# High and low parts for the down products of expert pairs 20 to 29, and their weights split in the first batch

## The chip, the cores and the metric

The kernel runs on one core of a Trainium2 chip. The metric is the device time of one execution in microseconds, the median of several runs. The core has five engines with queues of their own that meet only through semaphores: TensorE (PE, and PEld for its weight loads), VectorE (DVE), ScalarE (ACT), GpSimd (POOL), and SyncE (SP), which issues DMAs here.

## The reference

Eight sequences of 512 tokens with 128 features. The layer adds the product of two branches to its input: a state-space mixer with a short convolution, and a mixture of 64 experts with 8 chosen for each token, to which one shared expert is added. The change lies in the experts:

```python
xn = _layernorm(x, axis=-1)
...
aff = xf @ centroids.T
biased = aff + expert_biases
_, idx = jax.lax.top_k(biased, TOP_K)
w = jax.nn.sigmoid(sel)
w = w / (jnp.sum(w, axis=-1, keepdims=True) + 1e-08)
cw = jnp.zeros((T, E), dtype=x.dtype).at[jnp.arange(T)[:, None], idx].add(w)
h = jax.nn.silu(jnp.einsum('td,edf->etf', xf, W_up))
y = jnp.einsum('etf,efd->etd', h, W_down)
routed = jnp.einsum('etd,te->td', y, cw)
...
x = x + s * g
```

All 64 experts are computed for every token; the weight `cw` is zero for those not chosen.

## The kernel before

**Tiling.** A batch is one sequence of 512 tokens, which are the columns of all matmuls of the experts. Two experts of 64 hidden units make a pair of 128 rows: 32 pairs, and the shared expert as a 33rd of 64 rows. For each pair p three engines follow each other. `up(b, p)` on TensorE makes the hidden values in one of four PSUM banks, as three passes of type float32r (high and low parts of weights and inputs, `mm3`, lines 975 to 977). `activate(b, p)` on ScalarE applies SiLU in place (line 660). `weigh(b, p)` on VectorE multiplies by the routing weights `cwb` into one of seven buffers `prod` in SBUF (line 919). `down(b, p)` on TensorE then adds the pair's output to one bank (line 1131); it is a float32 product, which the trace shows as two matmuls of 128x512.

**Order.** Every engine walks through numbered slots by hand-written tables. At slot p TensorE does `up(b, p + 3)` and those `down` products that `DOWN_SLOT` puts there; pairs 20, 21 and 22 are in slot 24, 23 to 25 in slots 25 to 27, 26 in slot 30, 27 and 28 in slot 31, 29 in slot 32. ScalarE does `activate(b, p)`, VectorE `weigh(b, p)` at step p. Between them a `Mixer` puts the steps of the state-space scan of the same batch and of the entry of the next one.

**What stands beside pairs 20 to 29.** On ScalarE: the gate's `sz` and `btd` copies of the next batch (lines 577, 580), two exponentials with table loads around them (lines 584, 587, 660), the squares of `y` (line 647), and `ygt` (line 638), which TensorE's `outp` (line 1062) multiplies next. On VectorE: the routing of the next batch, from `biased` to `sig` (lines 783 to 818). TensorE transposes `sig` (`cwt`, line 1003), ScalarE copies that to `cws` (line 591), SyncE stores it to DRAM and loads it again, spread over partitions, as `cwb`. `weigh` of pair 0 of the next batch waits for that, and `up` of its pair 3 waits for this `weigh`. On POOL: `yg` (line 514), the RMS factors `sse` and `rs` (lines 520, 523), then the `spread` products of the next batch (line 479), which wait for VectorE's `da_lo`.

**Buffers.** `up(b, p)` waits until the pair four before it has been weighed. `weigh(b, p)` waits (`after_use`) until `down` of the pair seven before it is done. The weights of `down` are loaded once into `dn` in two halves.

Of the kernel before, what the change touches and what calls it, by code (L numbers as in the profile page):

```python
# [11 lines left out]
P = 128  # L12
# [49 lines left out]
def build(nc, x, w_proj, w_out_t, conv_w, rows, w_up, w_down, ws_up, ws_down, cw_rows, out):  # L62
# [17 lines left out]
    with ctx:  # L80
        def sb(name, shape, dt=F32):
            return ctx.enter_context(nc.sbuf_tensor(name, shape, dt))
# [8 lines left out]
        up_hi, up_lo = sb("up_hi", [P, NP + 1, P], F32R), sb("up_lo", [P, NP + 1, P], F32R)  # L91
        dn = sb("dn", [P, NP + 1, D])
        wp_hi, wp_lo = sb("wp_hi", [P, w_proj.shape[1]], F32R), sb("wp_lo", [P, w_proj.shape[1]], F32R)
# [130 lines left out]
        ws_up_landed, ws_down_landed, w_proj_landed = sem("ws_up_landed"), sem("ws_down_landed"), sem("w_proj_landed")  # L224
        s_piece = [sem(f"up_weights_{i}_landed") for i in range(4)]
        s_down = [sem(f"down_weights_{i}_landed") for i in range(2)]
        s_const = sem("constants_made")
        s_split_hi, s_split_lo = sem("weight_high_parts_made"), sem("weight_low_parts_made")
        s_setup = sem("setup_made")
        s_passed = sem("lone_waits_passed")  # L230
# [99 lines left out]
        def after_use(eng, b, p):  # L330

            if p >= DEPTH:
                down_done.wait(eng, b, p - DEPTH)
            else:
                down_done.wait_previous(eng, b, max(q for q in range(NQ) if (q - p) % DEPTH == 0))

# [6 lines left out]
        def dram_at(view, b):  # L343
# [19 lines left out]
        SPLITS = [up_quarter(q) for q in range(4)]  # L363
        HALF = NP // 2

        def split_low(eng, n):
            src, hi, lo = SPLITS[n]
            eng.wait_ge(s_split_hi, 2 + n + 1)
            eng.tensor_tensor(lo, land[n], hi.bitcast(F32), ALU.subtract).then_inc(s_split_lo, 1)

        @block.sync
        def _(sp):
# [70 lines left out]
        def _(pool):  # L443
            for s in (var_ready, rstd_ready, xw_ready, mix_ready, yg_ready, rs_ready, stated_ready,
                      spread_ready):
                s.start(pool)
# [79 lines left out]
            def add_residual(b):  # L526
# [23 lines left out]
        def _(act):  # L550
            for s in (xh_ready, sz_ready, btd_ready, xraw_ready, bt_ready, ct_ready, xc_ready, tap0_done, dt_exp,
                      grown_ready, decay_ready, affexp_ready, cw_kept, ss_ready, ygt_ready,
                      u_read, gate_ready):
                s.start(act)
# [110 lines left out]
            def gate(b):  # L665
# [303 lines left out]
        def _(pe):  # L969
# [132 lines left out]
            def up(b, p):  # L1102

                if p == 0:
                    xh_ready.wait(pe, b)
                    xl_ready.wait(pe, b)
                if p >= len(U_BANK):
                    prod_ready.wait(pe, b, p - len(U_BANK))
                elif p:
                    prod_ready.wait_previous(pe, b, p - len(U_BANK) + NQ)  # L1110
                else:
                    u_read.wait_previous(pe, b)
                n = P if p < NP else F
                if b == 0 and p < NP and p % QUARTER == 0:
                    pe.wait_ge(s_split_lo, 2 + p // QUARTER + 1)
                if p == NP:
                    apart(pe)
                mm3(bank[U_BANK[p % len(U_BANK)]][0:n, :], up_hi[:, p, 0:n], up_lo[:, p, 0:n], at(xh, b), at(xl, b))\
                    .then_inc(u_filled.sem, 1)

            def down(b, p):
                if p == 0:

                    fin_step.wait_previous(pe, b, 0)
                if b == 0 and p == NP:
                    pe.wait_ge(ws_down_landed, 16)
                elif b == 0 and p % HALF == 0:
                    pe.wait_ge(s_down[p // HALF], 16)
                (prod_ready if p < NP else u_read).wait(pe, b, p)
                n = P if p < NP else F  # L1130
                pe.matmul(bank[Y_BANK][:, :], dn[0:n, p, :], prod[0:n, p % DEPTH, :],  # L1131
                          start=(p == 0), stop=(p == NP)).then_inc(down_done.sem, 1)

# [70 lines left out]
```

## Time and profile before

| | before |
|---|---|
| median of 3 runs | 614.86 us (614.41 to 615.16) |
| the profiled execution | 613.96 us, its span 612.2 us |
| TensorE, weight loads | 574.1 us (94%), 382.9 us (63%) |
| VectorE, ScalarE, POOL | 382.7 us (63%), 299.5 us (49%), 213.9 us (35%) |
| granted TensorE clock, mean | 0.998 |

The span is what the profiler recorded of the core; the execution's own time is 1.8 us longer. The shares are means over the span. The eight batches follow each other with little difference, so a stretch of one batch, read closely, stands for the others. The fourth batch, from about 250 to 325 us, is the one read below.

### The profile page before, as it was taken

Reading aid. Unit: us, or ns where it says so; the run is one execution under the profiler, and the core shown is the slowest. Engines: PE = TensorE matmul, PEld = TensorE weight load, DVE = VectorE, ACT = ScalarE, POOL = GpSimd, SP = SyncE. Lnnn points to the kernel's source line nnn. Section 1 sums busy time; section 2 is a strip of 40 time slices with the busy share of each in tenths; the row PEclk is TensorE's granted clock in tenths of the full one; section 3 lists DMA queues with packets and bytes.
Section 4 is the critical chain, followed back from the end, with each engine's and each line's share of the span. In section 5 each row is a group of like instructions: output and inputs, shape, how many; then the busy total and the mean of one; then the engine's idle time right before and its main releaser. Section 6 shows DMA issues by size and latency. Waiting matters only on the chain.

```text
span 612.2 us, 8021 instructions
## 1 busy us (share of the span) xinstructions
PE 574.1 (94%) x2336; PEld 382.9 (63%) x2336; DVE 382.7 (63%) x927; ACT 299.5 (49%) x610; POOL 213.9 (35%) x278
## 2 busy tenths in 40 slices
PE   2389999999999999999999999999999999999996
PEld 2256775666756776656756677567666667566763
DVE  4557756665657738576576666677485774855542
ACT  4545363743638336463536526382364734455331
POOL 2234332444134520443315342245303452062330
PEclk9999999999999999999999999999999999999999
DMA  7254413443154341553215431444415532165310
GB/s 283 93 206 145 148 70 100 172 149 121 70 180 137 117 143 42 192 186 125 96 58 192 178 120 70 150 134 138 147 43 181 177 115 88 49 217 180 114 70 17
DMA packets 35115, 79.80 MB, mean 130 GB/s; under 512 B 3264, under 2 KB 17792, under 8 KB 34816
## 3 DMA queue, kind: packets, MB, share of 16 engines
q1 hardware_dynamic: 34416, 79.05, 37.2%
q8 instruction: 19, 0.31, 0.2%
q10 hardware_dynamic: 656, 0.24, 0.2%
q14 instruction: 24, 0.20, 0.1%
HBM read 76.13 MB, written 3.15 MB: 129 GB/s over the span
## 4 chain that ended last, share of the span: by engine, by line
PE 72%; ACT 14%; issue 7%; DVE 4%; DMA 2%; POOL 0%; POOLq 0%; SPq 0%; PEldq 0%; ACTq 0%; DVEq 0%
PE bank L1131 29%; PE bank L975 10%; PE bank L977 9%; PE bank L976 9%; PE bank L1078 5%; ACT bank L660 3%; ACT decay L629 3%; PE bank L1062 2%; PE bank L1082 2%; ACT L660 2%; ACT L623 2%; DVE xc L833 2%; ACT xraw L599 2%; PE bank L1041 1%; PE bank L1087 1%
## 5 line engine op out<-in xcount | busy, mean ns | idle before, releaser
L1131 PE MATMUL bank<-prod,dn 128*128 128x512 f32 x528 | 257.7, 593 | 0.0
L919 DVE TENSOR_TENSOR prod<-bank,cwb 128x512 f32<-128x512 f32 x256 | 171.0, 682 | 104.7 <-ACT bank L660 78.8
L660 ACT ACTIVATE bank<-bank 128x512 f32<-128x512 f32 x256 | 142.9, 582 | 57.2 <-PE bank L977 56.9
L975 PE MATMUL bank<-xl,up_hi 128*128 128x512 f32 (+1 forms) x264 | 147.8, 560 | 4.5 <-DVE prod L919 4.5
L1131 PEld LDWEIGHTS bank<-prod,dn 128*128 128x128 f32 x528 | 97.9, 189 | 56.1 <-issue 39.8
L977 PE MATMUL bank<-xh,up_hi 128*128 128x512 f32 (+1 forms) x264 | 105.4, 399 | 0.0
L976 PE MATMUL bank<-xh,up_lo 128*128 128x512 f32 (+1 forms) x264 | 104.9, 398 | 0.0
L491 POOL TENSOR_TENSOR mix<-decay,smask 128x512 f32<-128x512 f32 x32 | 42.1, 1316 | 137.8 <-DVE smask L856 137.8
L479 POOL TENSOR_TENSOR spread_hi<-upper,da_hi 128x512 fp32r<-128x512 f32 x32 | 39.7, 1241 | 133.5 <-DVE da_lo L775 106.0
L975 PEld LDWEIGHTS bank<-xl,up_hi 128*128 128x128 f32 (+1 forms) x264 | 50.2, 190 | 37.5 <-issue 24.2
L976 PEld LDWEIGHTS bank<-xh,up_lo 128*128 128x128 f32 (+1 forms) x264 | 50.3, 191 | 23.9 <-issue 20.6
L977 PEld LDWEIGHTS bank<-xh,up_hi 128*128 128x128 f32 (+1 forms) x264 | 49.8, 189 | 12.1
L833 DVE SCALAR_TENSOR_TENSOR xc<-xraw,conv_sb,xc 128x512 f32<-128x512 f32 x48 | 51.5, 1086 | 9.3 <-ACT xc L603 9.0
L514 POOL TENSOR_TENSOR yg<-y,sz 128x256 f32<-128x256 f32 x32 | 23.3, 728 | 68.7 <-DVE y L887 54.8
L577 ACT ACTIVATE sz<-bank 128x256 f32<-128x256 f32 x32 | 12.3, 385 | 58.7 <-PE bank L977 58.7
L1078 PEld LDWEIGHTS bank<-xdt,mix 128*128 128x128 f32 x256 | 32.3, 192 | 9.2 <-issue 7.7
L479 POOL TENSOR_TENSOR spread_lo<-upper,da_lo 128x512 fp32r<-128x512 f32 x32 | 36.8, 1150 | 0.0
L647 ACT ACTIVATE yint<-y 128x256 f32<-128x256 f32 x32 | 13.1, 411 | 44.1 <-DVE y L890 33.0
L1078 PE MATMUL bank<-xdt,mix 128*128 128x64 f32 x256 | 32.9, 271 | 0.0
L638 ACT ACTIVATE ygt<-bank 128x256 f32<-128x256 f32 x32 | 12.2, 380 | 32.1 <-PE bank L1054 32.1
L1062 PEld LDWEIGHTS bank<-w_out_sb,ygt 128*128 128x128 f32 x128 | 19.3, 191 | 12.2 <-issue 11.5
L530 POOL TENSOR_TENSOR S<-S,x_res 128x512 f32<-128x512 f32 x8 | 10.3, 1292 | 36.5 <-DVE S L927 36.5
(129 smaller groups left out, 716.8 us busy)
## 6 DMA issues: line engine op xcount, KB each, us to landing
cwb<-cw_rows SPq DMA_DIRECT2D x128, 512.0 KB, 4.3
x_tok<-x SPq DMA_DIRECT2D x8, 256.0 KB, 2.8
dn<-w_down SPq DMA_DIRECT2D x2, 1024.0 KB, 11.3
x_res<-x SPq DMA_DIRECT2D x8, 256.0 KB, 2.8
out<-S SPq DMA_DIRECT2D x8, 256.0 KB, 4.5
landing<-w_up SPq DMA_DIRECT2D x2, 512.0 KB, 8.9
cw_rows<-cws SPq DMA_DIRECT2D x16, 64.0 KB, 2.1
prod<-w_up SPq DMA_DIRECT2D x1, 512.0 KB, 6.2
```

The costliest lines, as they stand in the source:

```text
L479: pool.tensor_tensor(spread[:, j % 2, :, :], upper[:, :].unsqueeze(1).to_broadcast([P, H, P]), part[:, j, :].bitcast(F32).unsqueeze(2).to_ ...
L491: pool.tensor_tensor(mix[:, q, :, :], decay[:, j, :, :], smask[:, q, :].unsqueeze(1).to_broadcast([P, H, P]), ALU.mult).then_inc(mix_ready ...
L514: pool.tensor_tensor(yg[:, q, :], y[:, q, :], half(sz, b)[:, j, :], ALU.mult).then_inc(yg_ready.sem, 1)
L660: act.activation(hid[:, :], hid[:, :], ACT.Silu).then_inc(u_read.sem, 1)
L833: dve.scalar_tensor_tensor(xc[:, g, :], xraw[:, g, k:k + T], conv_sb[:, g, k:k + 1], xc[:, g, :], ALU.mult, ALU.add).then_inc(tap_done[g]. ...
L919: dve.tensor_tensor(prod[:, p % DEPTH, :], bank[U_BANK[p % len(U_BANK)]][:, :], cwb[:, i % BLOCKS, p % 2, :], ALU.mult)\
L975: pe.matmul(out_, lhs_hi, rhs_lo, start=start, stop=False)
L976: pe.matmul(out_, lhs_lo, rhs_hi, start=False, stop=False)
L977: return pe.matmul(out_, lhs_hi, rhs_hi, start=False, stop=stop)
L1062: last = pe.matmul(bank_of("outp", j)[:, 0:D], ygt[:, q, g * P:(g + 1) * P], w_out_sb[:, g, :], start=(g == 0), stop=(g == G - 1))
L1078: last = pe.matmul(ps[:, h * HP:(h + 1) * HP], mix[:, q, h, :], xdt[:, q, h * HP:(h + 1) * HP], start=True, stop=True)
L1131: pe.matmul(bank[Y_BANK][:, :], dn[0:n, p, :], prod[0:n, p % DEPTH, :], start=(p == 0), stop=(p == NP)).then_inc(down_done.sem, 1)
```

## The change

Ten pairs in a row, 20 to 29 (`SPLIT_PAIRS`), get the same three-pass product for `down` that `up` has. After `weigh`, ScalarE copies `prod` to a float32r tile `ph` (its high part), POOL subtracts that from `prod` into `pl` (the low part), and `down` is three float32r passes with weights `dn_hi` and `dn_lo`. Five buffers each of `ph` and `pl`; a `prod` buffer of such a pair is free once `low_ready` tells that the subtraction is done. ScalarE's copy of pair p - 1 stands after `activate(b, p)`, POOL's subtraction at the head of step p. `DOWN_SLOT` and the other tables stay. The weights of the ten pairs are moved to the end of `w_down`, land in a tile of their own and are split in the first batch: the high part by ScalarE at slot 4, the low part by POOL at slot 9. The other 22 pairs' weights land in two pieces of 11.

```diff
+SPLIT_PAIRS = list(range(20, 30))
...
+        ph, pl = sb("ph", [P, PARTS, T], F32R), sb("pl", [P, PARTS, T], F32R)
...
+            q = p - DEPTH if p >= DEPTH else max(q for q in range(NQ) if (q - p) % DEPTH == 0)
+            done, k = (low_ready, SPLIT_PAIRS.index(q)) if q in SPLIT_PAIRS else (down_done, q)
...
+            def low(b, p):
+
+                k = SPLIT_PAIRS.index(p)
+                high_ready.wait(pool, b, k)
+                after_parts_use(pool, b, k)
+                pool.tensor_tensor(pl[:, k % PARTS, :], prod[:, p % DEPTH, :], ph[:, k % PARTS, :].bitcast(F32),
+                                   ALU.subtract).then_inc(low_ready.sem, 1)
...
             def experts(b, mixer):
                 for p in range(NQ + 1):
+                    if p - 1 in SPLIT_PAIRS:
+                        low(b, p - 1)
...
+            def high(b, p):
+
+                k = SPLIT_PAIRS.index(p)
+                prod_ready.wait(act, b, p)
+                after_parts_use(act, b, k)
+                act.activation(ph[:, k % PARTS, :], prod[:, p % DEPTH, :], ACT.Copy).then_inc(high_ready.sem, 1)
+
             def experts(b, mixer):
                 for p in range(NQ):
                     if p:
                         activate(b, p)
+                    if p - 1 in SPLIT_PAIRS:
+                        high(b, p - 1)
...
+                if p in SPLIT_PAIRS:
+                    k = SPLIT_PAIRS.index(p)
+                    if b == 0 and k == 0:
+                        wait_split(pe, POOL_SPLITS[0])
+                    high_ready.wait(pe, b, k)
+                    low_ready.wait(pe, b, k)
+                    mm3(bank[Y_BANK][:, :], dn_hi[:, k, :], dn_lo[:, k, :], ph[:, k % PARTS, :], pl[:, k % PARTS, :],
+                        start=(p == 0), stop=(p == NP)).then_inc(down_done.sem, 1)
```

On ScalarE, from the SiLU of pair 23 (into `bank6`) to the copy `ygt` of chunk 2, before:

```order
L660 ACTIVATE bank6<-bank6 128x512
L584 ACT_TABLE_LOAD
L584 ACTIVATE dtu<-dtv 128x16
L587 ACTIVATE sig<-btd 128x256
L660 ACT_TABLE_LOAD
L660 ACTIVATE bank3<-bank3 128x512
L647 ACTIVATE yint,ss<-y 128x256
L638 ACTIVATE ygt<-bank2 128x256
```

and now, with the copies of pairs 22 and 23 (`ph`):

```order
L706 ACTIVATE bank6<-bank6 128x512
L722 ACTIVATE ph<-prod 128x512
L630 ACT_TABLE_LOAD
L630 ACTIVATE dtu<-dtv 128x16
L633 ACTIVATE sig<-btd 128x256
L706 ACT_TABLE_LOAD
L706 ACTIVATE bank3<-bank3 128x512
L722 ACTIVATE ph<-prod 128x512
L693 ACTIVATE yint,ss<-y 128x256
L684 ACTIVATE ygt<-bank2 128x256
```

Two copies more stand ahead of `ygt`, each behind the SiLU of the next pair. Further on, from `ygt` of chunk 3 to the SiLU of pair 31, ScalarE had before:

```order
L638 ACTIVATE ygt<-bank1 128x256
L660 ACTIVATE bank6<-bank6 128x512
L660 ACTIVATE bank3<-bank3 128x512
L660 ACTIVATE bank4<-bank4 128x512
L660 ACTIVATE bank5<-bank5 128x512
L591 ACTIVATE cws<-bank2 128x256
L660 ACTIVATE bank6<-bank6 128x512
```

and has now:

```order
L684 ACTIVATE ygt<-bank1 128x256
L706 ACTIVATE bank6<-bank6 128x512
L722 ACTIVATE ph<-prod 128x512
L706 ACTIVATE bank3<-bank3 128x512
L722 ACTIVATE ph<-prod 128x512
L706 ACTIVATE bank4<-bank4 128x512
L722 ACTIVATE ph<-prod 128x512
L706 ACTIVATE bank5<-bank5 128x512
L722 ACTIVATE ph<-prod 128x512
L637 ACTIVATE cws<-bank2 128x256
L706 ACTIVATE bank6<-bank6 128x512
```

The copies of pairs 26 to 29 alternate with the SiLUs of pairs 27 to 30, and `cws` stands behind the last of them. POOL, from `yg` of chunk 2 to the first `spread` of the next batch, before:

```order
L514 TENSOR_TENSOR yg<-y,sz 128x256
L520 TENSOR_SCALAR sse<-ss 128x1
L523 TENSOR_TENSOR rs<-sse,minus_half 128x1
L514 TENSOR_TENSOR yg<-y,sz 128x256
L520 TENSOR_SCALAR sse<-ss 128x1
L523 TENSOR_TENSOR rs<-sse,minus_half 128x1
L479 TENSOR_TENSOR spread_hi<-upper,da_hi 128x512
```

and now, with the ten subtractions (`pl`):

```order
L544 TENSOR_TENSOR yg<-y,sz 128x256
L568 TENSOR_TENSOR pl<-prod,ph 128x512
L550 TENSOR_SCALAR sse<-ss 128x1
L553 TENSOR_TENSOR rs<-sse,minus_half 128x1
L568 TENSOR_TENSOR pl<-prod,ph 128x512 x2
L544 TENSOR_TENSOR yg<-y,sz 128x256
L568 TENSOR_TENSOR pl<-prod,ph 128x512
L550 TENSOR_SCALAR sse<-ss 128x1
L553 TENSOR_TENSOR rs<-sse,minus_half 128x1
L568 TENSOR_TENSOR pl<-prod,ph 128x512 x6
L509 TENSOR_TENSOR spread_hi<-upper,da_hi 128x512
```

Four subtractions stand among chunk 3's steps, and six in a row between them and the `spread` products.

## Rows read from the trace of the kernel before

**Rows 1.** The page: busy time by engine, and the chain that ended last

```profile
PE 574.1 (94%) x2336; PEld 382.9 (63%) x2336; DVE 382.7 (63%) x927; ACT 299.5 (49%) x610; POOL 213.9 (35%) x278
...
PE 72%; ACT 14%; issue 7%; DVE 4%; DMA 2%; POOL 0%; POOLq 0%; SPq 0%; PEldq 0%; ACTq 0%; DVEq 0%
```

**Rows 2.** The chain in order of time, fourth batch: start us, us, what

```profile
304.84 2.58 PE bank L1131 x6
307.41 0.44 PE bank L1062 x4
307.86 0.23 PE bank L975
...
309.41 0.22 PE bank L1054 x2
...
314.25 0.28 PE bank L1003 x2
...
323.27 0.43 PE bank L975
```

**Rows 3.** Busy time by stretch: PE, PEld, DVE, ACT, POOL, clock, DMA share, GB/s

```profile
299.00:306.20 7.20, 7.20 (x38) 5.81 (x38) 5.30 (x23) 6.94 (x17) 0.76 (x2) 1.00 0.33 119
309.00:316.00 7.00, 7.00 (x28) 4.10 (x27) 5.70 (x13) 3.81 (x8) 0.00 (x0) 1.00 0.01 2
```

**Rows 4.** ScalarE's timeline, first and fourth batch: start, us, instruction [idle before, releaser]

```profile
44.35 0.63 ACT L615 ACTIVATE xc<-xc 128x512 f32<-128x512 f32 x1 [1.63 <-DVE xc L833]
...
299.02 0.38 ACT L577 ACTIVATE sz<-bank 128x256 f32<-128x256 f32 x1 [2.06 <-PE bank L977]
...
305.87 0.37 ACT L638 ACTIVATE ygt<-bank 128x256 f32<-128x256 f32 x1
...
309.66 0.38 ACT L638 ACTIVATE ygt<-bank 128x256 f32<-128x256 f32 x1 [2.45 <-PE bank L1054]
309.94 1.57 ACT L660 ACTIVATE bank<-bank 128x512 f32<-128x512 f32 x3
...
314.57 0.38 ACT L591 ACTIVATE cws<-bank 128x256 f32<-128x256 f32 x1 [2.08 <-PE bank L1003]
```

**Rows 5.** VectorE's timeline, fourth batch

```profile
310.57 0.69 DVE L919 TENSOR_TENSOR prod<-bank,cwb 128x512 f32<-128x512 f32 x1 [0.86 <-ACT bank L660]
...
311.76 0.42 DVE L809 TENSOR_TENSOR sig<-sig,replaced 128x256 f32<-128x256 f32 x1
...
313.15 0.16 DVE L814 TENSOR_SCALAR wsum<-wsum 128x4 f32<-128x4 f32 x1
...
313.56 0.43 DVE L818 TENSOR_TENSOR sig<-sig,wrec 128x256 f32<-128x256 f32 x1
...
322.01 1.29 DVE L919 TENSOR_TENSOR prod<-bank,cwb 128x512 f32<-128x512 f32 x2 [2.56 <-DMA cwb<-cw_rows]
```

**Rows 6.** POOL's timeline, fourth batch

```profile
319.53 1.04 POOL L479 TENSOR_TENSOR spread_hi<-upper,da_hi 128x512 fp32r<-128x512 f32 x1 [12.55 <-DVE da_lo L775]
```

**Rows 7.** The timelines of VectorE and POOL, start and first batch

```profile
8.47 1.11 DVE L729 TENSOR_SCALAR x_tok<-x_tok,mv,rstd 128x128 f32<-128x128 f32 x4 [1.69 <-POOL rstd L469]
...
42.96 4.25 DVE L833 SCALAR_TENSOR_TENSOR xc<-xraw,conv_sb,xc 128x512 f32<-128x512 f32 x3
...
64.63 2.44 DVE L729 TENSOR_SCALAR x_tok<-x_tok,mv,rstd 128x128 f32<-128x128 f32 x4
64.86 1.28 POOL L491 TENSOR_TENSOR mix<-decay,smask 128x512 f32<-128x512 f32 x1 [2.35 <-DVE smask L856]
```

**Rows 8.** Groups by line and shape: busy us, mean ns | idle before

```profile
L660 ACT ACTIVATE bank<-bank 128x512 f32<-128x512 f32 x256 | 142.9, 582 | 57.2 <-PE bank L977 56.9
...
L565 ACT ACTIVATE up_hi<-landing 128x1024 fp32r<-128x1024 f32 x2 | 2.1, 1040 | 0.0
...
L530 POOL TENSOR_TENSOR S<-S,x_res 128x512 f32<-128x512 f32 x8 | 10.3, 1292 | 36.5 <-DVE S L927 36.5
```

**Rows 9.** One tile's instructions, `xc`: ns min/median/max, first and last start

```profile
L833 DVE SCALAR_TENSOR_TENSOR xc<-xraw,conv_sb,xc x48: 736/1050/1524, 38.8 to 552.8; 128x512 f32<-128x512 f32 x48
```

More of the change, by code:

```diff
@@ L91, in build @@
         up_hi, up_lo = sb("up_hi", [P, NP + 1, P], F32R), sb("up_lo", [P, NP + 1, P], F32R)
-        dn = sb("dn", [P, NP + 1, D])
+        NS = len(SPLIT_PAIRS)
+        WHOLE_PAIRS = [p for p in range(NP + 1) if p not in SPLIT_PAIRS]
+        dn_hi, dn_lo = sb("dn_hi", [P, NS, D], F32R), sb("dn_lo", [P, NS, D], F32R)
+        dn = sb("dn", [P, len(WHOLE_PAIRS), D])
         wp_hi, wp_lo = sb("wp_hi", [P, w_proj.shape[1]], F32R), sb("wp_lo", [P, w_proj.shape[1]], F32R)
@@ L224, in build @@
         ws_up_landed, ws_down_landed, w_proj_landed = sem("ws_up_landed"), sem("ws_down_landed"), sem("w_proj_landed")
-        s_piece = [sem(f"up_weights_{i}_landed") for i in range(4)]
-        s_down = [sem(f"down_weights_{i}_landed") for i in range(2)]
+        s_piece = [sem(f"split_weights_{i}_landed") for i in range(5)]
+        s_whole = [sem(f"whole_down_weights_{i}_landed") for i in range(2)]
         s_const = sem("constants_made")
         s_split_hi, s_split_lo = sem("weight_high_parts_made"), sem("weight_low_parts_made")
+        s_split_lo_pool = sem("weight_low_parts_made_by_pool")
         s_setup = sem("setup_made")
@@ L330, in after_use, with after_parts_use @@
         def after_use(eng, b, p):
+            q = p - DEPTH if p >= DEPTH else max(q for q in range(NQ) if (q - p) % DEPTH == 0)
+            done, k = (low_ready, SPLIT_PAIRS.index(q)) if q in SPLIT_PAIRS else (down_done, q)
             if p >= DEPTH:
-                down_done.wait(eng, b, p - DEPTH)
+                done.wait(eng, b, k)
             else:
-                down_done.wait_previous(eng, b, max(q for q in range(NQ) if (q - p) % DEPTH == 0))
+                done.wait_previous(eng, b, k)
+        def after_parts_use(eng, b, k):
+            if k >= PARTS:
+                down_done.wait(eng, b, SPLIT_PAIRS[k - PARTS])
+            else:
+                down_done.wait_previous(eng, b, SPLIT_PAIRS[max(m for m in range(NS) if (m - k) % PARTS == 0)])
         def first(b):
@@ L363, in build @@
         SPLITS = [up_quarter(q) for q in range(4)]
-        HALF = NP // 2
+        SPLITS += [(w_down[:, (NP - NS) * D:], dn_hi[:, :, :].rearrange("p a t -> p (a t)"),
+                    dn_lo[:, :, :].rearrange("p a t -> p (a t)"))]
+        POOL_SPLITS = [4]
+        HALF_WHOLE = (NP - NS) // 2
         def split_low(eng, n):
@@ L368, in split_low, with wait_split @@
             eng.wait_ge(s_split_hi, 2 + n + 1)
-            eng.tensor_tensor(lo, land[n], hi.bitcast(F32), ALU.subtract).then_inc(s_split_lo, 1)
+            eng.tensor_tensor(lo, land[n], hi.bitcast(F32), ALU.subtract)\
+                .then_inc(s_split_lo_pool if n in POOL_SPLITS else s_split_lo, 1)
+        def wait_split(eng, n):
+            if n in POOL_SPLITS:
+                eng.wait_ge(s_split_lo_pool, POOL_SPLITS.index(n) + 1)
+            else:
+                eng.wait_ge(s_split_lo, 2 + n + 1)
         @block.sync
@@ L425, in _, with land_whole @@
             sp.dma_start(land_proj, w_proj).then_inc(w_proj_landed, 16)
-            def land_down(i):
-                sp.dma_start(dn[:, i * HALF:(i + 1) * HALF, :].rearrange("p a t -> p (a t)"),
-                             w_down[:, i * HALF * D:(i + 1) * HALF * D]).then_inc(s_down[i], 16)
+            def land_whole(i):
+                pairs = slice(i * HALF_WHOLE, (i + 1) * HALF_WHOLE)
+                sp.dma_start(dn[:, pairs, :].rearrange("p a t -> p (a t)"),
+                             w_down[:, i * HALF_WHOLE * D:(i + 1) * HALF_WHOLE * D]).then_inc(s_whole[i], 16)
             for n, (src, hi, lo) in enumerate(SPLITS):
-                if n == 3:
-                    land_down(0)
+                if n >= 3:
+                    land_whole(n - 3)
                 sp.dma_start(land[n], src).then_inc(s_piece[n], 16)
-            land_down(1)
             load(1)
@@ L542, in _, with splits_left @@
             mixer.advance(LAST)
-            for b in range(NB - 1):
+            def splits_left():
+                for n, slot in zip(POOL_SPLITS, LOWS_LATER):
+                    yield slot
+                    split_low(pool, n)
+            experts(0, Mixer(merge(scan(0), enter(1), splits_left())))
+            for b in range(1, NB - 1):
                 experts(b, Mixer(merge(scan(b), enter(b + 1))))
@@ L697, in _, with splits_left @@
             mixer.advance(LAST)
+            def splits_left():
+                for n, slot in zip(POOL_SPLITS, HIGHS_LATER):
+                    yield slot
+                    split_high(n, SPLITS[n][0], SPLITS[n][1])
             activate(0, 0)
             act.wait_ge(s_split_lo, 2 + 3)
-            experts(0, Mixer(merge(scan(0), enter(1))))
+            experts(0, Mixer(merge(scan(0), enter(1), splits_left())))
             for b in range(1, NB - 1):
@@ L1124, in down @@
                     fin_step.wait_previous(pe, b, 0)
[L1125 to L1132, printed above, removed]
+                if p in SPLIT_PAIRS:
[6 more added lines that the diff above has]
+                        start=(p == 0), stop=(p == NP)).then_inc(down_done.sem, 1)
+                else:
+                    k = WHOLE_PAIRS.index(p)
+                    if b == 0 and p == NP:
+                        pe.wait_ge(ws_down_landed, 16)
+                    elif b == 0 and k % HALF_WHOLE == 0:
+                        pe.wait_ge(s_whole[k // HALF_WHOLE], 16)
+                    (prod_ready if p < NP else u_read).wait(pe, b, p)
+                    n = P if p < NP else F
+                    pe.matmul(bank[Y_BANK][:, :], dn[0:n, k, :], prod[0:n, p % DEPTH, :],
+                              start=(p == 0), stop=(p == NP)).then_inc(down_done.sem, 1)
             def gate(b):
@@ L1184 @@
     row = np.concatenate([a["L0_ffn_expert_biases"], a["L0_attn_dt_bias"], a["L0_attn_A_log"]])
+    down_order = [p for p in range(E // 2) if p not in SPLIT_PAIRS] + SPLIT_PAIRS
     arrays = {
```

20 lines of the change are left out of this document (11 added, 9 removed).

## The prediction

> **What bounds the kernel now.** I read the page first: TensorE is busy for 94% of the span and carries 72% of the chain that ended last, ScalarE 14% [rows 1]. So the first reading is "TensorE-bound", and shorter TensorE work should pay one for one. The chain in order of time for the fourth batch [rows 2] bears that out piece by piece: from 304.84 to 323.27 it is all TensorE. Batches 1 to 7 look alike, so one batch is worked through and counted seven times; the eighth has no next batch to prepare and is treated apart.
>
> The second reading is how far the others are behind. ScalarE is busy for 6.94 of the 7.20 us from 299.0 to 306.2 [rows 3] and waits for TensorE again only before 309.66 [rows 4]. VectorE then works without a gap through the routing chain, whose last step, L818, ends at 313.56 + 0.43 = 313.99 [rows 5]; TensorE's transposes of it (`cwt`, L1003) start at 314.25 [rows 2]. From there a long way round begins: `cws` on ScalarE at 314.57 [rows 4], the store and the spreading DMAs, and `weigh` of pair 0 of the next batch at 322.01, 7.44 us after `cws`, for which VectorE waited 2.56 us [rows 5]. `up` of pair 3 of the next batch needs that `weigh`, which ends some 0.69 us on, at 322.70; TensorE comes to it at 323.27 [rows 2]. **The slack of this second path is 0.57 us a batch**, and that is the number that decides here: a gain after `cwt` is worth at most 0.57 us, and a later L818 or `cws` beyond that is paid in full.
>
> **What is removed.** Three whole products take 2.58 us [rows 2], so 0.86 us each. A split product is three passes of the kind that `up` uses, 0.23 us each [rows 2], 0.69 us. That is 0.17 us each, ten in a batch, 80 in all: 13.6 us if everything else keeps up.
>
> **ScalarE's copies, before `outp` of chunk 2.** Each copy of 128x512 is bounded by half of the 128x1024 copy, 0.52 us, and by a SiLU of 128x512 from PSUM, 0.58 us [rows 8]; I take 0.55, and 0.52 from start to start. The copy of pair 20 falls into the gap of 2.06 us before 299.02 [rows 4]. Those of pairs 21, 22 and 23 stand before `ygt` of chunk 2, in the stretch without gaps. They cost 1.56, of which some 0.25 fills the little waits there: `ygt` moves from 305.87 to about 307.2 and ends at 307.55. TensorE, with three split products from 304.84, is done at 306.91 and then waits for it: `outp` of chunk 2 starts at about 307.6 where it was 307.41. **So the first three products' gain, 0.5 us, is lost at once.** `up` 28 (0.69) and `down` 23 (0.69) follow, and the transposes of chunk 3's `yg` stand at 307.6 + 0.44 + 0.69 + 0.69 = 309.42, where they were 309.41 [rows 2].
>
> **VectorE's routing chain.** ScalarE's `ygt` of chunk 3 waits for these transposes, the SiLU of pair 27 follows at 309.94 [rows 4], `weigh` 27 after it at 310.57, and from there VectorE has no gap worth naming to L818 [rows 5]. None of these starts earlier than before. What TensorE saves on pairs 23 to 25 it spends waiting at `cwt`, since that waits for L818.
>
> **The copies ahead of `cws`.** In the new order ScalarE does the copy of pair 29 before `cws`. That copy waits for `weigh` 29, which VectorE runs right after L818. So `cws` starts 0.69 + 0.55 after L818's end, at 315.25 with a little for the signals; before it was 314.57. That is 0.68 us later against a slack of 0.57: **0.1 us a batch**. What the products of pairs 26 to 29 give TensorE (0.68 us) ends as a wait before `up` 3, since `weigh` 0 is late.
>
> **POOL's subtractions against VectorE.** A subtraction of 128x512 with two inputs in SBUF is nearest to the residual's addition, 1.29 us [rows 8]; ten make 13 us. POOL's longest idle stretch of the batch, 12.55 us [rows 6], has room for most of them, but they can't start before their copies are made, so from about 309 to 316 us POOL runs one after the other. From 309 to 316 it did nothing before [rows 3]. The trace shows what POOL and VectorE do to each other when both work in SBUF: three `scalar_tensor_tensor` of the taps took 4.25 us together while POOL made its spreads [rows 7], against 0.74 us for the quickest one [rows 9]; four `tensor_scalar` of `x_tok` took 2.44 us while POOL multiplied, and 1.11 us at the start with POOL idle [rows 7]. I read that as one engine starting when the other's instruction ends. In the routing chain L809 and L818 are products of two SBUF operands and L814 is a `tensor_scalar` [rows 5]; L806, L811 and L816 have one input, and `weigh` takes one of its two from PSUM; these I take to be left alone. L809 then waits between 0 and 1.29 us, say 0.6. POOL's next subtraction starts behind it, and L811 and `weigh` 28 take 0.95 of it, so L814 waits 0.3. L818 comes 0.2 after the next one has started, unless the copy of pair 28, which needs `weigh` 28, is not there yet and POOL stands idle: between 0 and 1.1, say 0.3. **I take 1.2 us a batch.** The ends are 0 (each finds POOL between two instructions) and 2.7 (all three at their worst, which would have to come together); the forecast's own range goes from 0.6 to 2.2. VectorE delays L743 and L783 in the same way around 302, but there 0.6 us of slack before `up` 28 takes it.
>
> The page "GPSIMD Engine Reference" of the Trainium skill (section "Key points") says that POOL shares its SBUF interfaces with VectorE, with contention for VectorE instructions in a two-port mode or with two SBUF inputs. The trace agrees for both kinds, with the rows just named; it is the rule that speaks against this change. Without it the sum would be that of the first rival, 613.9; with it, the forecast's.
>
> **What is hidden.** The first batch's extra weight split is one ScalarE copy of 128x1280 (1.3 us by the 128x1024 row [rows 8]), beside a wait of 1.63 us [rows 4], and one POOL subtraction of some 2.5 x 1.29 = 3.2 us, with 2.35 us of idle before its multiplication at 64.86 alone [rows 7]; uncovered it would cost up to 1 us, once. The bytes loaded are the same. `weigh` now frees a `prod` buffer at the subtraction, earlier than at the product. The five `ph`/`pl` buffers are free when the copy of pair 25 comes, since `down` 20 is done by then.
>
> **The sum.** Seven batches at 0.1 + 1.2 = 1.3 us: +9.1. The eighth has no routing chain and no `cws`; there the ten products' 1.7 us should come through: -1.7. On the profiled execution's 613.96 us that gives 621.4. The median of the runs, 614.86, is 0.90 above that execution: **622.3 us**.
>
> **The rivals.**
> **Cheap collisions:** L809, L814 and L818 find POOL between two subtractions, or so small an instruction as L814 (128x4) isn't held. Then 7 x 0.1 - 1.7 = -1.0: 613.9, spread 612 to 616. For it: nothing in the trace shows so small an operation beside POOL. Against: POOL has no gaps in this stretch by the replay above.
> **TensorE keeps its gain** (the other side): the place is `outp` of chunk 2 and `cwt`. If the copies sink into ScalarE's gaps, so that `ygt` ends by 306.9, and L818 comes earlier by what TensorE saves ahead of it, the whole 13.6 us or a good part comes through: 601.3 to 611. It decides from the point where `cwt` starts over 0.6 us earlier against `up` 3 of its batch. For it: the 94% and the chain. Against: ScalarE's stretch without gaps, and `cws` behind the copy of pair 29.
> **POOL becomes the bound:** if each subtraction and VectorE's instructions beside it wait for each other, a subtraction costs up to 1.29 + 0.66 us and the last ones reach TensorE late; about 2 us more a batch, 14 us: 636. Against: `down` 29 comes some 2.9 us after L818, about when its low part is due.
>
> **How the numbers follow.** Forecast (0.6 to 2.2 in the collision term: 618 to 629) 0.60; cheap collisions 0.17; TensorE keeps its gain 0.15; POOL the bound 0.08. Of the cheap collisions I count 0.06 as faster and 0.11 as within 0.2%; 0.2% is about what a measurement of this kernel can tell from no change. Faster 0.15 + 0.06 = 0.21, same 0.11, slower 0.60 + 0.08 = 0.68. The range 611 to 629 leaves out most of the last two cases, 0.20.
>
> **What would show it.** In the new profile: split passes of 0.23 us; a TensorE wait before `outp` (for `ygt`) and before `up` of pair 3 (for `prod`); `cws` some 1.25 us after L818's end; L809, L814 or L818 longer than 0.42, 0.16 and 0.42 us; a batch longer by some 1.3 us. If L809 to L818 keep their lengths, the collision term is wrong; if `cwt` starts earlier in its batch, the ScalarE step is.

## The result and the profile after

| | before | after |
|---|---|---|
| median of 5 runs beside each other | 614.49 us (613.24 to 615.16) | 621.72 us (620.56 to 623.79) |
| the profiled execution, its span | 613.96, 612.2 us | 620.56, 618.8 us |

The ratio is 1.0124, with a 95% interval of 1.0096 to 1.0151: 7.2 us slower. The page of the changed kernel, busy times, the chain that ended last, and some groups by line (they answer to [rows 1, 8]):

```profile
PE 565.8 (91%) x2416; PEld 396.1 (64%) x2416; DVE 392.3 (63%) x927; ACT 342.9 (55%) x691; POOL 320.7 (52%) x359
...
PE 48%; ACT 20%; issue 10%; DMA 9%; DVE 9%; POOL 1%; SPq 1%; ACTq 1%; POOLq 0%; DVEq 0%
...
L1035 PE MATMUL bank<-xl,up_hi 128*128 128x512 f32 (+1 forms) x264 | 139.4, 528 | 17.4 <-DVE prod L979 17.4
L568 POOL TENSOR_TENSOR pl<-prod,ph 128x512 fp32r<-128x512 f32 x80 | 104.9, 1324 | 32.6 <-ACT ph L722 32.0
...
L722 ACT ACTIVATE ph<-prod 128x512 fp32r<-128x512 f32 x80 | 50.0, 625 | 12.1 <-DVE prod L979 12.1
```

TensorE is busy for 8.3 us less and carries 48% of the chain instead of 72%. Its first pass of `up` (L1035, before L975) now waits 17.4 us in all for `weigh`, where it was 4.5. DMAs went from 2% to 9% of the chain: the way from `cws` to `weigh` 0, which had slack before, now sets the end of a batch. The chain in order of time, fourth batch, start us, us, what (answers to [rows 2]):

```profile
311.59 0.28 ACT ygt L684
311.87 0.14 issue
312.01 0.68 PE bank L1122 x4
...
313.39 0.23 PE bank L1035
313.62 0.23 PE bank L1036
313.85 0.23 PE bank L1037
314.08 0.23 PE bank L1114 x2
...
315.25 0.69 DVE prod L979
315.94 0.47 DVE sig L866
316.43 0.99 DVE sig L869
...
319.16 0.69 DVE prod L979
320.02 0.40 issue
320.42 0.37 ACT cws L637
320.81 0.53 SPq L424
321.38 2.10 DMA cw_rows<-cws
323.50 4.09 DMA cwb<-cw_rows
327.67 0.70 DVE prod L979
328.42 0.51 PE bank L1035
```

`outp` of chunk 2 (L1122) waits for `ygt`; the split product of pair 23 (three passes, 313.39 to 314.08) comes ahead of the transposes of chunk 3 (L1114). Then the routing chain runs, then `weigh` 29 (319.16), the copy of pair 29, `cws`, the two DMA steps, `weigh` 0, and `up` 3. VectorE's timeline of this stretch (answers to [rows 5]):

```profile
316.43 0.98 DVE L869 TENSOR_TENSOR sig<-sig,replaced 128x256 f32<-128x256 f32 x1
...
317.78 0.68 DVE L979 TENSOR_TENSOR prod<-bank,cwb 128x512 f32<-128x512 f32 x1
318.38 0.20 DVE L874 TENSOR_SCALAR wsum<-wsum 128x4 f32<-128x4 f32 x1
...
318.82 0.42 DVE L878 TENSOR_TENSOR sig<-sig,wrec 128x256 f32<-128x256 f32 x1
```

ScalarE's (answers to [rows 4]):

```profile
318.49 0.63 ACT L722 ACTIVATE ph<-prod 128x512 fp32r<-128x512 f32 x1 [1.22 <-DVE prod L979]
...
319.88 0.63 ACT L722 ACTIVATE ph<-prod 128x512 fp32r<-128x512 f32 x1 [0.27 <-DVE prod L979]
320.42 0.36 ACT L637 ACTIVATE cws<-bank 128x256 f32<-128x256 f32 x1
```

and POOL's (answers to [rows 3, 6]):

```profile
313.31 5.24 POOL L568 TENSOR_TENSOR pl<-prod,ph 128x512 fp32r<-128x512 f32 x4
319.20 2.69 POOL L568 TENSOR_TENSOR pl<-prod,ph 128x512 fp32r<-128x512 f32 x2 [0.65 <-ACT ph L722]
```

L869 (before L809) takes 0.98 us instead of 0.42, inside POOL's row of four subtractions, which ends at 318.55. L874 (before L814) takes 0.20 instead of 0.16. L878 (before L818) keeps its 0.42: it falls into POOL's gap from 318.55 to 319.20, which is there because POOL waits for the copy of pair 28, and that for `weigh` 28. `cws` starts at 320.42, 1.18 us after L878's end at 319.24; before it was 0.58.

**Where the 6.6 us between the two spans are.** A batch is taken from the start of its `up` 3 to that of the next one. Batches 2 to 7 are given as a mean; the eighth runs to the end of the span. The medians are those of all runs of a kernel, the other columns are read from its profiled execution.

| kernel | median of runs | first `up` 3 at | batch 1 | 2 to 7, each | batch 8 |
|---|---|---|---|---|---|
| before | 614.49 | 33.57 | 73.20 | 72.14 | 72.62 |
| after | 621.72 | 33.64 | 75.01 | 73.15 | 71.27 |
| `cws` first | 617.85 | 34.28 | 74.00 | 72.76 | 71.25 |
| no subtractions | 617.79 | 35.43 | 73.43 | 72.63 | 71.01 |
| no copies | 633.54 | 35.53 | 75.23 | 74.48 | 71.01 |
| products alone | 609.04 | 36.83 | 72.87 | 71.03 | 71.02 |
| pairs 24 to 29 | 620.20 | 33.88 | 74.69 | 72.89 | 71.89 |
| pairs 24 to 29, `cws` first | 617.10 | 34.23 | 74.38 | 72.36 | 71.91 |
| pairs 10 to 19 | 620.05 | 34.59 | 77.52 | 72.58 | 71.70 |
| pairs 8 to 19 | 635.79 | 33.35 | 80.51 | 74.46 | 73.27 |
| pairs 15 to 20 | 607.93 | 35.81 | 72.62 | 71.34 | 71.66 |
| pairs 16 to 19 | 610.12 | 33.94 | 72.95 | 71.60 | 71.98 |
| pairs 13 to 20 | 609.16 | 34.29 | 72.93 | 71.44 | 71.66 |

After minus before: start +0.07, batch 1 +1.81, six batches at +1.01 (6.06), batch 8 -1.35; together 6.6 us. The path over `cws` sets each of the six batches: `up` 3 starts 0.75 us after `weigh` 0 in every one, where it was 0.91 to 1.42 us before. The kernel before took 614.5 to 614.9 us in the runs beside the experiments, and the ratios below are against those.

### The profile page after: what moved, and what is told of

The parts are those of the page before. It is cut to its first block, busy times and chain, and to the rows that moved or that the text cites. A ratio compares the mean times of both kernels' runs of the same rounds, so it can differ in the third digit from the quotient of the medians.

```text
span 618.8 us, 8586 instructions
## 1 busy us (share of the span) xinstructions
PE 565.8 (91%) x2416; PEld 396.1 (64%) x2416; DVE 392.3 (63%) x927; ACT 342.9 (55%) x691; POOL 320.7 (52%) x359
## 4 chain that ended last, share of the span: by engine, by line
PE 48%; ACT 20%; issue 10%; DMA 9%; DVE 9%; POOL 1%; SPq 1%; ACTq 1%; POOLq 0%; DVEq 0%
PE bank L1201 16%; PE bank L1035 7%; PE bank L1037 6%; PE bank L1036 6%; DMA cwb<-cw_rows 5%; ACT bank L706 5%; PE bank L1138 4%; DVE prod L979 3%; ACT L706 3%; DMA cw_rows<-cws 3%; ACT decay L675 2%; ACT ph L722 2%; ACT L669 1%; DVE xc L893 1%; PE bank L1122 1%
## 5 line engine op out<-in xcount | busy, mean ns | idle before, releaser
L1201 PE MATMUL bank<-prod,dn 128*128 128x512 f32 (+1 forms) x368 | 181.3, 594 | 0.0
L706 ACT ACTIVATE bank<-bank 128x512 f32<-128x512 f32 x256 | 145.6, 584 | 42.2 <-PE bank L1037 41.8
L1035 PE MATMUL bank<-xl,up_hi 128*128 128x512 f32 (+1 forms) x264 | 139.4, 528 | 17.4 <-DVE prod L979 17.4
L568 POOL TENSOR_TENSOR pl<-prod,ph 128x512 fp32r<-128x512 f32 x80 | 104.9, 1324 | 32.6 <-ACT ph L722 32.0
L1201 PEld LDWEIGHTS bank<-prod,dn 128*128 128x128 f32 (+1 forms) x368 | 68.7, 188 | 37.6 <-issue 24.1
L1035 PEld LDWEIGHTS bank<-xl,up_hi 128*128 128x128 f32 (+1 forms) x264 | 50.2, 190 | 49.3 <-issue 25.3
L722 ACT ACTIVATE ph<-prod 128x512 fp32r<-128x512 f32 x80 | 50.0, 625 | 12.1 <-DVE prod L979 12.1
L1035 PE MATMUL bank<-pl,dn_hi 128*128 128x512 f32 x80 | 32.8, 411 | 0.0
```

Source lines behind the costliest of these rows:

```text
L568: pool.tensor_tensor(pl[:, k % PARTS, :], prod[:, p % DEPTH, :], ph[:, k % PARTS, :].bitcast(F32), ALU.subtract).then_inc(low_ready.sem, 1)
L706: act.activation(hid[:, :], hid[:, :], ACT.Silu).then_inc(u_read.sem, 1)
L722: act.activation(ph[:, k % PARTS, :], prod[:, p % DEPTH, :], ACT.Copy).then_inc(high_ready.sem, 1)
L1035: pe.matmul(out_, lhs_hi, rhs_lo, start=start, stop=False)
L1201: pe.matmul(bank[Y_BANK][:, :], dn[0:n, k, :], prod[0:n, p % DEPTH, :], start=(p == 0), stop=(p == NP)).then_inc(down_done.sem, 1)
```

## The experiments

All edits are against the changed kernel. The first six take the ten pairs' delays apart.

**The copy of pair 29 behind `cws`.**

```diff
+                    late = p - 1 == SPLIT_PAIRS[-1]
-                    if p - 1 in SPLIT_PAIRS:
+                    if p - 1 in SPLIT_PAIRS and not late:
                         high(b, p - 1)
...
                     mixer.advance(p)
+                    if late:
+                        high(b, p - 1)
```

> The whole change, but ScalarE does the copy of pair 29 behind cws instead of ahead of it. Theory (the path cws, DMA, weigh 0, up 3 sets the batch, and the copy stands on it): cws starts about 0.4 us after L818's end instead of 1.18, the batch gets 0.6 us shorter, seven times, 621.7 becomes about 617.5. Rival (the products wait for POOL's low parts, or the lower granted clock is what costs): no change, 621.7, or slower, since the last low part comes 0.8 us later.

617.85 us, ratio 1.0051 (1.0032 to 1.0070). ScalarE's timeline, fourth batch:

```profile
318.50 0.39 ACT L637 ACTIVATE cws<-bank 128x256 f32<-128x256 f32 x1 [0.23 <-PE bank L1066]
318.78 0.62 ACT L722 ACTIVATE ph<-prod 128x512 fp32r<-128x512 f32 x1
```

`sig` ended at 317.90 here, so `cws` is back at 0.60 us behind it: the position in ScalarE's queue is what held it. A batch is 0.39 us shorter, of the 0.6 expected. `cws` comes 0.58 us earlier, but the way from it to `weigh` 0 took 7.53 us on the mean of six batches instead of 7.35; single batches of either kernel lie between 7.00 and 7.77. The median fell by 3.9 us, close to the forecast, the profiled execution by 2.7. Of these 2.7, 1.0 are batch 1, which goes with the granted clock at its start (last section), so the 3.9 are not all the price of this one position.

**POOL's subtractions left out.**

```diff
-                    if p - 1 in SPLIT_PAIRS:
-                        low(b, p - 1)
...
+            pool.memset(pl[:, :, :].bitcast(F32), 0.0).then_inc(s_parts, 1)
...
                     high_ready.wait(pe, b, k)
-                    low_ready.wait(pe, b, k)
```

> Leaves out POOL's subtractions (the low parts are zero all the time); copies and three-pass products stay. Theory (POOL's subtraction keeps L809 waiting, 0.55 us a batch in the changed kernel's trace): L809 is back at 0.42 us, the batch 0.55 us shorter, 617.9. Rival (TensorE waits for the low parts): well below that, 612 or less. Rival (ScalarE's copies alone cost it): no change, 621.7.

617.79 us, ratio 1.0055 (1.0037 to 1.0073). VectorE's timeline, fourth batch:

```profile
315.59 0.42 DVE L869 TENSOR_TENSOR sig<-sig,replaced 128x256 f32<-128x256 f32 x1
```

The multiplication is back at 0.42 us, `cws` comes 0.60 us earlier after `up` 3, and a batch is 0.52 us shorter. The delay ahead of it stays: `weigh` 27 comes 59.87 us after `up` 3 as in the changed kernel, and 59.50 before. So the subtractions cost 0.5 us a batch by this one instruction, and nothing upstream. The total meets the expected 617.9 partly by luck: the start is 1.8 us later than in the changed kernel, by the memset (see the last section), and batch 1 is 1.6 us shorter.

**ScalarE's copies left out.**

```diff
-                    if p - 1 in SPLIT_PAIRS:
-                        high(b, p - 1)
...
-                high_ready.wait(pool, b, k)
+                prod_ready.wait(pool, b, p)
...
+            pool.memset(ph[:, :, :].bitcast(F32), 0.0).then_inc(s_parts, 1)
```

> Leaves out ScalarE's copies (the high parts are zero, POOL subtracts zero from prod as soon as it is weighed); subtractions and three-pass products stay. Theory (the copies delay ygt of chunk 2, and cws): outp of chunk 2 follows its down products at once, cws follows cwt at once, the batch is 1.6 us shorter than with the change, about 71.4 us: 608 to 611, with L809 still held. Rival (POOL against VectorE is the main cost): 617 or more.

633.54 us, ratio 1.0297 (1.0259 to 1.0335): a miss of over 20 us. VectorE's timeline and then POOL's, fourth batch:

```profile
314.50 1.51 DVE L863 TENSOR_TENSOR replaced<-replaced,biased 128x256 f32<-128x256 f32 x1
...
320.68 1.33 DVE L871 TENSOR_TENSOR sig<-sig,replaced 128x256 f32<-128x256 f32 x1
...
323.39 1.32 DVE L880 TENSOR_TENSOR sig<-sig,wrec 128x256 f32<-128x256 f32 x1
```

```profile
314.39 1.35 POOL L571 TENSOR_TENSOR pl<-prod,ph 128x512 fp32r<-128x512 f32 x1
...
316.69 5.04 POOL L571 TENSOR_TENSOR pl<-prod,ph 128x512 fp32r<-128x512 f32 x4
323.15 1.28 POOL L571 TENSOR_TENSOR pl<-prod,ph 128x512 fp32r<-128x512 f32 x1 [1.41 <-DVE prod L981]
```

The first half of the theory held: `ygt` of chunk 2 is back at 55.20 us after `up` 3 (55.17 before, 56.48 with the change). But three multiplications of 0.42 us now take 1.3 to 1.5, all on the path. The first holds `weigh` 24 up, and `up` 28 waits 0.54 us for that. Two of them show how they are held: POOL's subtractions end at 315.74 and 324.43, VectorE's instructions that began just behind their start end at 316.01 and 324.71, 0.3 us later. In these runs an instruction with two SBUF operands that begins while POOL subtracts ends 0.3 us after that subtraction: each of the three does so in seven batches here, and L869 in seven of the changed kernel. `weigh`, which has one operand in PSUM, keeps 0.68 us beside POOL in the changed kernel (317.78). The Trainium skill, "GPSIMD Engine Reference", section "Key points", names two SBUF inputs as a case of contention with POOL; these rows agree. What follows for the changed kernel: the copies, which wait for `weigh`, hold POOL back, and so only one of the multiplications is hit there.

**The products alone** (no copies, no subtractions).

```diff
-                    high_ready.wait(pe, b, k)
-                    low_ready.wait(pe, b, k)
+                    prod_ready.wait(pe, b, p)
...
+            pool.memset(ph[:, :, :].bitcast(F32), 0.0).then_inc(s_parts, 1)
+            pool.memset(pl[:, :, :].bitcast(F32), 0.0).then_inc(s_parts, 1)
```

> Leaves out copies and subtractions (high and low parts zero); only the three-pass products stay, and they wait for weigh as before. Theory (0.17 us a product reaches the end, but for what the path through cws and the DMAs keeps): the batch 1.2 us shorter than before the change, the last one 1.7: about 604. Rival (all of it reaches the end): 614.5 - 13.6 = 600.9. Rival (a split product isn't quicker on the path than a whole one): 614.

609.04 us, ratio 0.9910 (0.9887 to 0.9934), 5 us above what was expected. 3.3 us are the two memsets at the start. The rest is in the batches: 72.14 - 71.03 = 1.11 us each are gained, not the 1.72 of ten products. `cws` starts 62.87 us after `up` 3, 0.63 earlier than before: that is what the four products ahead of chunk 3's transposes (pairs 20 to 23) give. Those of pairs 24 and 25 lie beside the routing chain, which doesn't wait for them. What the products beside and after the chain give beyond the slack ends as a wait before the next `up` 3, which now starts 0.75 to 0.89 us after `weigh` 0. So with the parts for nothing, pairs 20 to 29 would still have paid no more than 0.33 (batch 1) + 6 x 1.11 + 1.60 = 8.6 us of the 13.6.

**Pairs 24 to 29.**

```diff
-SPLIT_PAIRS = list(range(20, 30))
+SPLIT_PAIRS = list(range(24, 30))
```

> Only pairs 24 to 29 are split, so no copy stands ahead of ygt of chunk 2; the rest as in the change. Theory (the copies of 21 to 23 put outp of chunk 2, and with it weigh 27, 0.4 us later in each batch): weigh 27 is back at 59.5 us after up 3 (59.87 with the change), the batch 0.35 to 0.4 us shorter than with the change, the last batch gains 1.0 instead of 1.35: about 619.3. Rival (those copies cost nothing that ends on the path): 622, by what the last batch lacks.

620.20 us, ratio 1.0088 (1.0073 to 1.0104). `weigh` 27 is back at 59.49 us after `up` 3: without the copies of pairs 21 to 23 ahead of `ygt`, nothing upstream is late. The collision (0.97 us) and the late `cws` stay. A batch is 0.26 us shorter than with the change, of the 0.35 to 0.4 expected; `cws` comes 0.39 us earlier, the way from it to `weigh` 0 took 0.14 longer.

**Pairs 24 to 29, and `cws` first.** Both edits above together.

```diff
-SPLIT_PAIRS = list(range(20, 30))
+SPLIT_PAIRS = list(range(24, 30))
...
+                    if late:
+                        high(b, p - 1)
```

> Pairs 24 to 29 alone are split, and the copy of pair 29 stands behind cws: the two ScalarE delays are taken out together, the collision of VectorE's sig multiplication (0.55 us) stays. Theory (delays add along one path, cwt to cws to weigh of pair 0 to up 3, and only what exceeds its slack of 0.57 us is paid): sig ends 63.5 us after up 3 as with pairs 24 to 29, cws starts 0.6 behind it at 64.07, weigh of pair 0 about 7.5 later at 71.6, the next up 3 at 72.3 against 72.1 before; last batch -0.7: 614 to 616, best 614.9, the time of the kernel before. Rival (what each change saved alone simply adds: 3.9 and 1.5 us off 621.7): 616.3 or above. A second rival: with ScalarE's late copy gone, POOL's next subtraction meets another multiplication of the chain, sig ends later than 63.6, and the time stays near 618.

617.10 us, ratio 1.0050 (1.0031 to 1.0069). Batches 2 to 7 went as the theory of one path has it: `sig` ends 63.51 us after `up` 3, `cws` starts at 64.10, `weigh` 0 at 71.49, and a batch takes 72.36 us (expected 72.3). The total missed by 2.2 us, and came out nearer to the rival's 616.3: batch 1 is 1.18 us longer than before and the start 0.66 later, which the expectation had at nothing. The two aren't told apart. By the batches the savings alone, simply added, give 73.15 - 0.39 - 0.26 = 72.50 us, 0.14 above what was measured, and single batches differ by more (72.24 to 72.77). The second rival is out: `sig` didn't end later than 63.6.

The other five ask whether the place decides: the same change on pairs that lie ahead of the routing chain.

**Pairs 10 to 19.**

```diff
-SPLIT_PAIRS = list(range(20, 30))
+SPLIT_PAIRS = list(range(10, 20))
```

> The same change for pairs 10 to 19 instead of 20 to 29. Theory (it is the place that costs, not the splitting: there ScalarE waits for TensorE 1 to 6 us at a time, POOL for VectorE, and no routing chain, ygt or cws of the next batch stands behind them): all of slots 20 to 35 comes 1.7 us earlier in each batch, 13.6 us in all: 601 to 604. Rival (POOL beside VectorE costs wherever it stands, here before x_tok and the mix products): 610 to 616. Rival (the product that follows its weigh more closely waits for its low part): over 616.

620.05 us, ratio 1.0079 (1.0062 to 1.0095): a miss of 16 us. **Pairs 8 to 19** went worse:

```diff
-SPLIT_PAIRS = list(range(20, 30))
+SPLIT_PAIRS = list(range(8, 20))
```

> The change for the twelve pairs 8 to 19. Theory: 0.17 us a batch and pair more than with pairs 10 to 19, 2.7 us less: 598.5 to 601.5. Rival (pairs 8 and 9 run into ScalarE's four SiLUs in a row and the first mix products): the same as with ten pairs, or slower.

635.79 us, ratio 1.0347 (1.0331 to 1.0362). The chain that ended last, first of the pairs 10 to 19, then of 8 to 19:

```profile
PE 50%; issue 14%; ACT 13%; POOL 12%; DVE 6%; DMA 3%; POOLq 0%; ACTq 0%; DVEq 0%; SPq 0%
```

```profile
PE 48%; POOL 15%; issue 14%; ACT 12%; DVE 7%; DMA 2%; POOLq 0%; ACTq 0%; DVEq 0%; SPq 0%
```

POOL, at 1% in the changed kernel, is a bound here. POOL's timeline of the pairs 10 to 19 shows why:

```profile
285.73 2.52 POOL L568 TENSOR_TENSOR pl<-prod,ph 128x512 fp32r<-128x512 f32 x2
288.21 1.28 POOL L521 TENSOR_TENSOR mix<-decay,smask 128x512 f32<-128x512 f32 x1
```

`mix` of the third chunk, which the scan waits for, stands behind two subtractions, 31.2 us after `up` 3 (257.00). Before it was at 30.2 us. The next kernel, with pairs 15 to 20, has it at 30.2 us too, after an idle stretch:

```profile
281.48 1.28 POOL L521 TENSOR_TENSOR mix<-decay,smask 128x512 f32<-128x512 f32 x1 [2.34 <-DVE smask L916]
```

With pairs 10 to 19 this is the smaller part of the loss, though: batches 2 to 7 are 0.44 us longer than before, batch 1 is 4.32 longer. There POOL's split of the weights, which the change does once, stands just ahead of the first subtraction, and the third `mix` comes 36.2 us after `up` 3:

```profile
57.91 2.94 POOL L391 TENSOR_TENSOR dn_lo<-landing_dn,dn_hi 128x1280 fp32r<-128x1280 f32 x1
```

No run has these pairs without that split in batch 1. With pairs 8 to 19 both parts are large: batch 1 is 7.31 us longer, the six others 2.32 each.

**Pairs 15 to 20.**

```diff
-SPLIT_PAIRS = list(range(20, 30))
+SPLIT_PAIRS = list(range(15, 21))
```

> Six pairs, 15 to 20. Theory (TensorE's 0.17 us a product comes through where the copies fall in ScalarE's waits, the subtractions in POOL's wait of 6.7 us before the last mix product, and all lies ahead of the transposes of chunk 3): the batch 1.0 us shorter than before, 8.2 us in all: 606 to 608. Rival (POOL's queue holds back state_d and mix as with pairs 10 to 19): 612 or more.

607.93 us, ratio 0.9895 (0.9878 to 0.9913): faster than both kernels, as expected. A batch is 0.80 us shorter than before, of 6 x 0.17 = 1.02. (The profiled execution took 609.87 us; its start came 2.2 us later than before.) VectorE's timeline has the routing chain undisturbed, and ScalarE's has no copy ahead of `cws`, which comes 0.59 us after `sig`:

```profile
311.12 0.43 DVE L869 TENSOR_TENSOR sig<-sig,replaced 128x256 f32<-128x256 f32 x1
...
312.92 0.43 DVE L878 TENSOR_TENSOR sig<-sig,wrec 128x256 f32<-128x256 f32 x1
```

```profile
313.94 0.38 ACT L637 ACTIVATE cws<-bank 128x256 f32<-128x256 f32 x1 [2.09 <-PE bank L1063]
```

**Fewer and more around them**, pairs 16 to 19 and pairs 13 to 20.

```diff
-SPLIT_PAIRS = list(range(20, 30))
+SPLIT_PAIRS = list(range(16, 20))
```

> Four pairs, 16 to 19. Theory: 0.68 us a batch, 5.4 us in all: 609. Rival (a subtraction costs its place in POOL's queue whatever pair it is): 613 or more.

```diff
-SPLIT_PAIRS = list(range(20, 30))
+SPLIT_PAIRS = list(range(13, 21))
```

> Eight pairs, 13 to 20. Theory, if POOL's queue still has room: 1.36 us a batch, 10.9 us in all: 603.6. Rival (pairs 13 and 14 stand ahead of chunk 1's steps on POOL, and x_tok's tensor_scalars on VectorE wait for them): no better than with six pairs.

610.12 us, ratio 0.9923 (0.9908 to 0.9937), and 609.16 us, ratio 0.9913 (0.9897 to 0.9930). Four pairs gain 0.54 us a batch of 0.68, six 0.80, eight 0.70: the seventh and eighth pair gain nothing, as the rival had it (the theory of 603.6 us is out). Which of POOL's steps they delay wasn't taken apart.

## Why the prediction was right, and where its terms were off

**The whole.** Predicted 622.3 us and slower; measured 621.72. The mechanism it chose decided: TensorE's gain ends as waits, the path from `sig` over `cws` to `weigh` 0 sets the batch. Against the profiled execution it forecast +7.4 us; 6.6 came. Two terms of a batch were off, in opposite directions (over seven batches 2.6 us too little upstream, 4.2 us too much in the collisions), so the closeness of the sum is in part luck.

**Products.** Three passes of 0.23 us (313.39 to 314.08) against 0.86: 0.17 saved each, as worked out. The eighth batch gave 1.35 us of the 1.7 it was to give.

**Upstream of the routing chain: forecast 0.0, measured 0.37 us.** `ygt` of chunk 2 ended 1.31 us later, as forecast (305.87 to 307.2). But the transposes of chunk 3's `yg` came 58.70 us after `up` 3 (314.08 less 255.38), where it was 58.33 (309.41 less 251.08). The step that failed is the one that let the four matmuls of `outp` keep the 0.44 us which the chain had for them before [rows 2]. TensorE's timeline before has them at 0.61 us, of which 0.16 lay beside the end of the product ahead (which ended at 307.41):

```profile
307.25 0.61 PE L1062 MATMUL bank<-w_out_sb,ygt 128*128 128x128 f32 x4
```

After a wait there is nothing to lie beside, and the chain has them at 0.68 us (312.01); they also started 0.11 later than reckoned. The wait itself was smaller than forecast, 0.2 us a batch for `ygt` instead of 0.7 (307.6 less 306.91). Without the subtractions it is 0.8. TensorE's waits by what ended them (us in all, times, the longest), first of the changed kernel, then without subtractions:

```profile
PE bank L1122 <- ACT ygt L684: 1.2, 7, 0.2
```

```profile
PE bank L1122 <- ACT ygt L684: 5.4, 7, 0.8
```

With the subtractions POOL holds the small `dtv` of 128x16 (L800, before L740), which takes 0.91 us instead of 0.17. `weigh` 23 comes some 0.7 us later for that, `up` 27 waits 0.33 us for it, and TensorE reaches `outp` later. This costs nothing on the path, since `ygt` comes no later for it.

**Collisions: forecast 1.2 us, measured 0.60.** L809 was put at 0.6 and took 0.56 more. L814, put at 0.3, took 0.04 more, and L818, put at 0.3, nothing. The prediction had named the case for L818 (POOL idle because the copy of pair 28 isn't there) and gave it too little weight; the run without copies shows that the pacing by the copies does it, since without them L818's multiplication takes 1.32 us.

**`cws`: forecast 0.68 us later behind L818's end, measured 0.60** (1.18 less 0.58). Moving the one copy gave that back (0.60 behind `sig`).

**The slack of 0.57 us: 0.54 was absorbed.** `cws` came 65.05 - 63.50 = 1.55 us later in its batch (0.37 + 0.60 + 0.60 = 1.57) and the next `up` 3 1.01 later. It came out close, but one batch was a thin base for it: the way from `cws` to `weigh` 0 took 7.21 to 7.72 us in the six batches before. In place of 0.0 + 1.2 + 0.1 = 1.3 a batch the sum is 0.37 + 0.60 + 0.60 - 0.54 = 1.03.

**Batch 1: put at nothing above the others, measured 0.80 more than they lost.** The clock of its first microseconds (last section) goes with it; that it is the cause wasn't tried. The split of the weights, which the prediction held to be hidden, is not the cause: POOL works on the low part from 56.54 to 59.49, the second `mix` behind it comes 2.5 us later than before, but the third only 0.54 later (31.83 against 31.29 us after `up` 3), as much as the first had been ahead of the split (20.23 against 19.69).

**The rivals.** The cheap collisions are out as a whole, since a batch is 0.52 us shorter without subtractions; for two of the three instructions they came true, as L818 found POOL idle and L814 met only the last 0.17 us of a subtraction. TensorE keeping its gain is out with the parts made as here: of 13.6 us, 1.35 reached the end, in the eighth batch. With the parts for nothing up to 8.6 us come through, a good part, as this rival had it. POOL as the bound is out here, as four subtractions in a row take 5.24 us, 1.31 each, unslowed; with pairs 8 to 19 it came true, in another way than the rival had it: steps that others wait for stand behind the subtractions.

## What to carry to other kernels

Before work is put on engines with idle time, look at what stands behind it in their queues: here one copy ahead of `cws` cost 0.39 us in each batch, of 1.01 lost, and the same split on six pairs that lie between the scan's steps on POOL and the routing chain on VectorE ended at 607.93 us. A path with 0.57 us of slack caps what a shorter TensorE can give after it branches, and takes over as soon as it is made later. To leave out a step is no clean way to price it where that step also paces another engine: leaving out the copies cost 12 us.

## What the runs showed of the hardware

**A memset on POOL holds VectorE too.** Four `tensor_scalar` of `x_tok`, 1.11 us at the start before [rows 7], in the kernel with the products alone, VectorE's timeline and then POOL's:

```profile
8.34 4.89 DVE L788 TENSOR_SCALAR x_tok<-x_tok,mv,rstd 128x128 f32<-128x128 f32 x4 [1.69 <-POOL rstd L500]
```

```profile
8.18 2.23 POOL L582 MEMSET ph<- 128x2560 f32 x1
10.35 2.23 POOL L583 MEMSET pl<- 128x2560 f32 x1
```

They end at 13.23, 0.65 us after the second memset. This is the 3.3 us that the kernel starts later. With one memset (no subtractions) they take 2.72 us.

**The granted clock at the start of batch 1 differs between executions that do the same there.** From 33.5 to 37.5 us it is 1.00 before and 0.50 (1.2 of 2.4 GHz) after:

```profile
33.50:37.50 4.00, 3.93 (x11) 3.15 (x12) 1.21 (x2) 0.10 (x1) 0.00 (x0) 1.00 0.87 347
```

```profile
33.50:37.50 4.00, 3.86 (x9) 3.11 (x10) 1.28 (x2) 0.00 (x0) 0.00 (x0) 0.50 0.94 374
```

The columns are those of [rows 3]. In the 5.5 us ahead of that TensorE was busy for 1.11 us before and 0.80 after, at a granted clock of 1.00 and 0.81. In the first 4 us from `up` 3 the clock was 0.50 in the profiled executions of the changed kernel, the products alone, pairs 24 to 29 in either order, 16 to 19 and 13 to 20. Their batch 1 is 1.35 to 2.02 us longer than the mean of batches 2 to 7. It was 1.00 in those of the kernel before, `cws` first, no subtractions, no copies and pairs 15 to 20, where batch 1 is 0.75 to 1.28 us longer. (Pairs 10 to 19 and 8 to 19, where POOL makes batch 1 longer still, are left aside.) It isn't the kernel alone: over the executions of the kernel before, the mean granted clock went from 0.983 to 0.998. What set the clock wasn't tried.
